# Reordering the edge stage of a one-block vision tower: seam loads, mode constants, layer-norm moments and token forming moved between steps and engines

## The chip, the cores and the metric

The kernel runs on one NeuronCore of a Trainium2 chip. The metric is the device time of one execution in microseconds (us), from start to end on that core. Lower is better. Median of three runs of the kernel before: 325.8 us (325.25 to 327.74).

The engines are TensorE (PE, matmuls; PEld is its weight load), VectorE (DVE), ScalarE (ACT), GpSimd (POOL) and SyncE (SP), which here issues DMAs. Each runs its own instruction list in order and waits on semaphores.

## The reference

Sixteen images of 3 x 256 x 256 go through one block.

```python
gray  = einsum('bchw,c->bhw', x, (0.2989, 0.587, 0.114))
edges = conv2d(gray, scharr, padding='SAME')           # two 3x3 filters
h     = sqrt(edges ** 2).sum(axis=1) / 2               # 16 x 256 x 256: 256 tokens of 256 channels
u     = layernorm(h)                                   # then once more inside, with gamma and beta
K     = einsum('hn,nl->lh', C, exp(Lambda[:, None] * arange(256))).real   # from 64 complex modes
h     = h + causal_convolution(u, K) + D * u           # written with FFTs
h     = h + ffn(layernorm(h))                          # 256 -> 1024 -> 256, ternary weights, 8-bit activations
```

## The kernel before

**Units.** A unit is two images times 128 of their 256 rows: rows on the 128 partitions, 2 x 256 columns. There are 16 units, and unit u holds token tiles 2u and 2u+1. The program has an edge stage (all 16 units), a convolution loop (`near`, `natural`, 16 groups of channels) and the feed-forward loop.

**One unit in the edge stage.** SP loads the three colours (`load_unit`, four slots, so unit u waits until unit u-4 has been turned to gray). ACT scales the red plane (`red`, L761). DVE adds green and blue (`to_gray`, L1330 and L1333). ACT rounds the gray to fp16 (`high_gray`, L769). POOL subtracts to get the fp16 rest (`low_gray`, L579). PE applies both filters as 18 banded matmuls of 128 x 512 (`edges`, L955). ACT takes absolute values out of PSUM (`magnitudes`, L779). DVE adds the two maps into `h` (`edge_sum`, L1338).

**Tokens.** Units form five groups (0 to 3, 4 to 7, 8 to 11, 12 to 13, 14 to 15). The one image row per group that needs gray rows of the other half (the seam) is computed apart and written into `h` by a small DMA (`patch`, L755). Then DVE takes `bn_stats` of each tile (`token_stats`, L1347) and works out mean and inverse root of the variance in a chain of small dependent operations (`token_scales`: `moment_steps` L339 to L345, `rsqrt_steps` L349 to L354, L1367). ACT scales each unit (`token`, L791) and rounds it to fp16 (L797); POOL subtracts to get the rest (`low_part`, L584); the last unit's scaling and rest are DVE's (`last_tokens`).

**Constants.** The convolution's taps come from 64 complex modes. POOL makes rates (`rates`), powers (`magnitudes`, L537) and factors (`factors`, `turned`); DVE makes angles, powers, a basis and the taps (`mode_angles`, `mode_powers`, `mode_basis`, `mode_matrices`, `mode_far`, `filter_taps`, `filter_parts`, `filter_states`); PE transposes and multiplies (L964, L981, L984, L969, L990, L992). The taps go to HBM (`filters`) and come back as Toeplitz blocks (`load_toeplitz`).

**Order.** Each engine runs a loop over steps k, written out by hand; all pieces above are put at fixed steps. At step k, DVE does `to_gray(k+2)`, `edge_sum(k-1)`, then extra pieces; ACT does `magnitudes(k-1)`, a `patch`, `red(k+3)`, `high_gray(k+2)`, `token(k-9)`; POOL does `low_gray(k+2)`, `low_part(k-9)`; PE does `edges(k)` and a constant piece. The gray parts have three slots. Whatever an engine waits for holds back all that stands behind it in its list. PE's largest-tap broadcast (`largest_tap`, L992) stands behind `edges(7)` and waits for DVE's `filter_parts` of step 8.

**After the edges.** PE runs `state(0)`, `state(1)`, `state(2)`; `state(i)` needs DVE's `state_products(i-1)`. Then `near(0)` starts the convolution loop, once all tokens are there.

Of the kernel before, what the change touches and what calls it, by code (L numbers as in the profile page):

```python
# [9 lines left out]
def build_vit_block(nc, x, scharr, gamma, beta, lam_re, lam_im, c_re, c_im, d_skip, w_gate, w_up, w_down, out):  # L10
# [30 lines left out]
    NG_A = len(GROUPS)  # L41
    FIRST = 4
# [31 lines left out]
    with ctx:  # L74
# [92 lines left out]
        he = work[:, 12 * L:12 * L + 2 * QW].rearrange("p (o w) -> p o w", o=2)  # L167
        kf = work[:, 3 * L:3 * L + CR * P].rearrange("p (c l) -> p c l", l=P)
# [18 lines left out]
        st = sb("st", [P, 8, 6], fp32)  # L187
        mv = sb("mv", [P, 2, 8], fp32)
        nr = sb("nr", [P, 2, 4, 8], fp32)
# [24 lines left out]
        s_seamx = sem("s_seamx")  # L214
        s_raw = [sem(f"s_raw{i}") for i in range(3)]
# [44 lines left out]
        s_nr = sem("s_nr")  # L260
        s_z = sem("s_z")
# [108 lines left out]
        def _(sp):  # L370
# [9 lines left out]
            def load_seam():  # L380

                for q in range(NQ):
# [43 lines left out]
            for u in range(UG):  # L426
                load_unit(u)
            load_small()
            load_seam()
            for u in range(UG, NU):  # L430
                load_unit(u)
                if u == 9:
                    sp.wait_ge(s_seam, 1)
                    sp.dma_start(seam_rows.rearrange("s b (q w) -> q (s b) w", q=NQ), he[:, 0, :]).then_inc(s_seamd, 16)
                if u == NU - 2:
                    sp.wait_ge(s_kpair, 1)
                    sp.dma_start(filters.rearrange("p l c e -> p (l c e)"), kpair.rearrange("p l c e -> p (l c e)")).then_inc(s_kd, 16)
# [4 lines left out]
            load_weights(0)  # L442
            for i in (TS - 2, TS - 1):
                load_toeplitz(i)
            for i in (1, 2):
                load_weights(i)
# [37 lines left out]
        def _(pool):  # L484
# [34 lines left out]
            def rates():  # L519

                pool.wait_ge(s_lam, 64)
# [49 lines left out]

            def clear(i):
# [13 lines left out]
            rates()  # L586
# [13 lines left out]
            magnitudes()  # L600
            low_gray(1)
            for k in range(NU + 9):
                if k + 2 < NU:
                    low_gray(k + 2)
                if k == 0:
                    factors()
                if k == 1:
                    turned()
                if k == 10:
# [3 lines left out]
                    pool.wait_ge(s_zlo, k - 9)  # L613
# [3 lines left out]
                if 9 <= k < NU + 8:  # L617
                    low_part(k - 9)
# [113 lines left out]
        def _(act):  # L732
            def load_lam():

                for i, vec in enumerate((lam_re, lam_im)):
                    for half in (0, N):
# [894 lines left out]
```

## Time and profile before

| | us |
|---|---|
| median of the runs | 325.8 |
| the profiled execution's own time | 325.21 |
| its span | 323.4 |
| TensorE busy | 234.4 (72%) |
| VectorE busy | 244.6 (76%) |
| ScalarE busy | 179.6 (56%) |
| GpSimd busy | 187.2 (58%) |

The profiled execution is 0.6 us below the median. The engines' shares are averages over three stages. In the trace the edge matmuls run from 17.46 to 101.84 us, the convolution loop starts at 130.09, and the feed-forward part follows at about 192 us.

### The profile page before, as it was taken

The numbers are of one execution on the slowest core, as the hardware profiler recorded it, in microseconds if no ns is written. First come the engines' busy times: TensorE is split into PE (matmuls) and PEld (weight loads), VectorE is DVE, ScalarE is ACT, GpSimd is POOL, SyncE is SP. The second block draws the span as 40 slices with busy tenths as digits, with TensorE's granted clock in tenths as the row PEclk, the third lists the DMA queues.
The fourth block names the chain that finished last, engine by engine and source line by source line (L and its number), as shares of the span: only waits on it lengthen the run. The fifth ranks groups of instructions, "written<-read, shape, count | busy, mean of one in ns | idle before, by whom it ended". The sixth has DMA issues, their size and how long they took to land.

```text
span 323.4 us, 5532 instructions
## 1 busy us (share of the span) xinstructions
PE 234.4 (72%) x1840; PEld 134.1 (41%) x1840; DVE 244.6 (76%) x509; ACT 179.6 (56%) x287; POOL 187.2 (58%) x291
## 2 busy tenths in 40 slices
PE   0089987289995232996979765757978978898984
PEld 0034342034442000774858651323634545455652
DVE  3773999977978995564644348897979997997993
ACT  4323515208769655139293832737678758758740
POOL 3694612113644455999875300467678588857871
PEclk9999999859999656999999995995999999999999
DMA  4918816549960970497999120032443744656677
GB/s 162 316 28 259 269 63 208 188 130 234 221 167 1 195 260 2 107 228 140 222 185 231 31 38 2 0 65 55 78 99 76 122 101 94 146 116 130 125 164 198
DMA packets 80551, 44.08 MB, mean 136 GB/s; under 512 B 44937, under 2 KB 80137, under 8 KB 80523
## 3 DMA queue, kind: packets, MB, share of 16 engines
q1 hardware_dynamic: 80196, 43.74, 57.5%
q8 instruction: 12, 0.20, 0.3%
q14 instruction: 13, 0.11, 0.1%
q10 hardware_dynamic: 330, 0.03, 0.1%
HBM read 29.31 MB, written 4.49 MB: 105 GB/s over the span
## 4 chain that ended last, share of the span: by engine, by line
DVE 36%; issue 15%; POOL 15%; PE 13%; SPq 8%; ACT 8%; DMA 3%; ACTq 0%; POOLq 0%; DVEq 0%
POOL toe L690 6%; PE psum L955 5%; DVE ptm L1539 4%; PE psum L1035 3%; DVE toe L1535 3%; SPq L388 3%; POOL h L706 3%; POOL fr L513 2%; DVE st L1347 2%; ACT img L802 2%; DVE gray_b L1330 2%; DVE gray_b L1333 2%; DVE h L1338 2%; DVE z L1394 2%; PE psum L1049 2%
## 5 line engine op out<-in xcount | busy, mean ns | idle before, releaser
L955 PE MATMUL psum<-mixed,bparts 128*128 128x512 f16 x288 | 68.6, 399 | 20.2 <-POOL mixed L579 19.7
L955 PEld LDWEIGHTS psum<-mixed,bparts 128*128 128x128 f16 x288 | 28.7, 101 | 58.3 <-issue 25.0
L690 POOL TENSOR_SCALAR toe<-toe,ptm 128x1024 f16<-128x1024 f32 x31 | 34.8, 1124 | 20.9 <-DVE ptm L1551 18.7
L888 ACT ACTIVATE raw<-psum,gsc 128x1024 f32<-128x1024 f32 x32 | 35.6, 1112 | 18.2 <-POOL gsc L683 7.8
L1535 DVE TENSOR_TENSOR toe<-psum,raw 128x1024 f32<-128x1024 f32 x30 | 36.5, 1218 | 9.8 <-ACT raw L888 9.3
L579 POOL TENSOR_TENSOR mixed<-gray_b,mixed 128x512 f16<-128x512 f32 x16 | 18.2, 1141 | 43.3 <-ACT mixed L769 43.2
L1095 PE MATMUL psum<-wgT,mixed 128*128 128x512 bf16 x128 | 34.8, 397 | 10.7 <-ACT mixed L876 10.5
L1452 DVE SCALAR_TENSOR_TENSOR h<-psum,ksc,h 128x512 f32<-128x512 f32 x16 | 15.9, 994 | 28.4 <-PE psum L1049 28.2
L1539 DVE TENSOR_REDUCE ptm<-toe 128x1 f32<-128x1024 f32 x30 | 36.3, 1211 | 0.5
L1095 PE MATMUL psum<-wuT,mixed 128*128 128x512 bf16 x128 | 34.6, 395 | 0.0
L1114 PE MATMUL psum<-wdT,toe 128*128 128x256 f16 x256 | 34.0, 277 | 0.0
L641 POOL TENSOR_TENSOR h<-h,bias 128x512 f32<-128x512 f32 x16 | 32.1, 2062 | 0.0
L584 POOL TENSOR_TENSOR zlo<-z,zhi 128x512 f16<-128x512 f32 x15 | 17.4, 1158 | 17.7 <-ACT zhi L797 17.7
L1035 PE MATMUL psum<-toe,zhi 128*32 128x128 f16 x448 | 26.8, 324 | 0.0
L1114 PEld LDWEIGHTS psum<-wdT,toe 128*128 128x128 f16 x256 | 25.5, 99 | 3.0
L1035 PEld LDWEIGHTS psum<-toe,zhi 128*32 128x32 f16 x448 | 23.7, 233 | 3.6 <-issue 3.5
L779 ACT ACTIVATE toe<-psum 128x1024 f32<-128x1024 f32 x16 | 16.2, 1013 | 12.9 <-PE psum L955 12.8
L1017 PE MATMUL psum<-zhi,state_w 128*128 128x512 f16 x16 | 7.0, 440 | 21.2 <-DVE img L1394 17.0
L1035 PE MATMUL psum<-toe,zlo 128*32 128x128 f16 x224 | 22.4, 318 | 0.0
L769 ACT ACTIVATE mixed<-gray_b 128x512 f16<-128x512 f32 x16 | 10.1, 630 | 21.4 <-DVE gray_b L1333 21.2
L1095 PEld LDWEIGHTS psum<-wgT,mixed 128*128 128x128 bf16 x128 | 11.8, 101 | 22.9 <-ACT mixed L876 14.0
L791 ACT ACTIVATE z<-h,nr 128x256 f32<-128x256 f32 x30 | 16.2, 588 | 8.0 <-DVE nr L1367 8.0
(228 smaller groups left out, 512.1 us busy)
## 6 DMA issues: line engine op xcount, KB each, us to landing
img<-in_x_dram SPq DMA_DIRECT2D x16, 768.0 KB, 6.2
toe<-filters SPq DMA_DIRECT2D x14, 512.0 KB, 6.6
out_dram<-h SPq DMA_DIRECT2D x32, 128.0 KB, 2.0
toe<-filters SPq DMA_DIRECT2D x14, 256.0 KB, 7.3
raw<-in_L_ffn_w_gate_dram SPq DMA_DIRECT2D x1, 1024.0 KB, 12.0
gray_b<-filters SPq DMA_DIRECT2D x2, 512.0 KB, 7.3
img<-in_L_ffn_w_up_dram SPq DMA_DIRECT2D x1, 1024.0 KB, 9.7
img<-in_L_ffn_w_down_dram SPq DMA_DIRECT2D x1, 1024.0 KB, 11.5
```

The costliest lines, as they stand in the source:

```text
L579: pool.tensor_tensor(gparts[:, u % PS, 1, :, 1:H + 1], gray[:, u % GS], gparts[:, u % PS, 0, :, 1:H + 1], op=ALU.subtract).then_inc(s_glo, 1)
L584: pool.tensor_tensor(zlo[:, tokens_of(u), :], z32[:, u % UG], zhi[:, tokens_of(u), :], op=ALU.subtract).then_inc(s_zlo, 1)
L641: pool.tensor_tensor(h[:, t, ch], h[:, t, ch], bias[:, s:s + 1, ch].broadcast_to((P, B, UC)), op=ALU.add).then_inc(s_hb, 1)
L690: pool.tensor_scalar(pq[:, n % QR, :], prod[:, n % PR, :], ptm[:, 2, n % TR:n % TR + 1], HMAGIC, op0=ALU.mult, op1=ALU.add).then_inc(s_pq, 1)
L779: nc.scalar.activation(maps[:, u % 2], psum[:, 2 * (u % 2):2 * (u % 2) + 2, :], ACT.Abs).then_inc(s_abs, 1)
L888: nc.scalar.activation(gate[:, c % 2].rearrange("p (j n) -> p j n", j=2), psum[:, 0:2, :], ACT.Silu, scale=gsc[:, 0, bass.ds(n, 1)]).then_ ...
L955: last = T.matmul(dst, bparts[:, bp, 3 * o + dx, :], gparts[:, u % PS, gp, :, dx:dx + H], start=(dx + i == 0), stop=(dx + i == 4))
L1035: last = T.matmul(psum[32 * j:32 * j + NT, 4 + g % 2, P * q:P * q + P], z[:, 0:NT, g * CG + c], blocks[:, c // CR, :, c % CR, e], start=(k ...
L1095: last = T.matmul(bank[b0 + j], xT[:, c % 2, k, :], w[:, k, IC // 2 * j:IC // 2 * (j + 1)], start=(k == 0), stop=(k == KC - 1))
L1114: last = T.matmul(dst, pT[:, c % QR, o, :], wdT[:, o, :], start=False, stop=(o == IC - 1))
L1535: V.tensor_tensor(prod[:, n % PR].rearrange("p (j n) -> p j n", j=2), psum[:, 2 + 2 * (n % 2):4 + 2 * (n % 2), :], gate[:, n % 2].rearrang ...
L1539: V.tensor_reduce(ptm[:, 0, n % TR:n % TR + 1], prod[:, n % PR, :], axis=AX.X, op=ALU.max, apply_absolute_value=True).then_inc(s_am, 1)
```

## The change

All edits are in the edge stage; the program from `near(0)` on is as before.

- SP: the mode rates' inputs are two loads behind unit 1 (before: four, issued by ACT). The seam rows come in 8 loads of all three colours, four behind unit 4 and four behind unit 5 (before: 24 loads of one colour, ahead of unit 4). Weight loads stand ahead of the taps' store or ahead of the last Toeplitz blocks.
- POOL: `rates` stands behind `low_gray(0)`; `magnitudes`, `factors`, `turned` at steps 1, 3, 4. Three of the five moment chains (`token_chain`, eight columns each) run here at steps 8, 11, 14, with a power instead of the Newton steps.
- DVE: the mode pieces stand at other steps, `filter_parts` is cut in two (steps 11 and 13), the seam's 18 tap passes become two products and two sums, the chains of groups 3 and 4 run in one go at steps 16 and 17, and `state_products(0)` follows `last_tokens`.
- PE: its constant pieces stand at steps 3, 6, 9, 10 and 12, the last cut off `largest_tap`.
- ACT: tokens are formed at steps 10 to 18 in lots of one to three; patches at steps 6, 9, 13, 15, 17.

```diff
+    CHAIN = 14
+    PATCH_AT = (6, 9, 13, 15, 17)
+    STATS_AT = {7: ((0, 0),), 8: ((0, 1),), 10: ((1, 0),), 11: ((1, 1),), 14: ((2, 0), (2, 1)), 16: ((3, 0), (3, 1)), 17: ((4, 0), (4, 1))}
+    CHAIN_AT = (8, 11, 14)
+    TOKENS_AT = {10: (0,), 11: (1,), 12: (2,), 13: (3, 4), 14: (5,), 15: (6, 7), 16: (8, 9), 17: (10, 11, 12), 18: (13, 14, 15)}
...
# SP
-                        for c in range(CH):
-                            sp.dma_start(seam_x[p:p + B, c, :, at:at + hi - lo], x[:, c, P - 2 + r:P + 1 + r, lo:hi]).then_inc(s_seamx, 16)
+                        sp.dma_start(seam_x[p:p + B, :, :, at:at + hi - lo], x[:, :, P - 2 + r:P + 1 + r, lo:hi]).then_inc(s_seamx, 16)
...
-            for u in range(UG):
+            for u in range(2):
+                load_unit(u)
+            load_lam()
+            for u in range(2, UG):
                 load_unit(u)
             load_small()
-            load_seam()
             for u in range(UG, NU):
                 load_unit(u)
-                if u == 9:
+                if u < UG + 2:
+                    load_seam(range(2 * (u - UG), 2 * (u - UG) + 2))
+                if u == 10:
...
# POOL
+            def token_chain(g):
+                pool.wait_ge(s_st, 2 * (g + 1))
+                v, y, t, d = (nr[:, g % 3, i, :] for i in range(4))
+                me, se, mo, so = (st[:, g % 2, :, i] for i in (1, 2, 4, 5))
+                factor = (1.0 + EPS) / ZS ** 2
+                tt(v, se, so, ALU.add)
+                tt(d, me, mo, ALU.subtract)
+                tt(t, me, mo, ALU.add)
+                ts(v, v, factor / H, (EPS / ZS) ** 2, ALU.mult, ALU.add)
+                tt(d, d, d, ALU.mult)
+                ts(d, d, factor / 4, None, ALU.mult)
+                tt(v, v, d, ALU.add)
+                tt(y, v, half_power[:, :], ALU.pow)
+                tt(d, y, y, ALU.mult)
+                tt(d, d, v, ALU.mult)
+                ts(d, d, -0.5, 1.5, ALU.mult, ALU.add)
+                tt(y, y, d, ALU.mult)
+                ts(t, t, -0.5, None, ALU.mult)
+                pool.tensor_tensor(d, t, y, op=ALU.mult).then_inc(s_nrp, 1)
...
             low_gray(0)
-            magnitudes()
+            pool.wait_ge(s_glo, 1)
+            rates()
             low_gray(1)
-            for k in range(NU + 9):
+            for k in range(TAIL):
                 if k + 2 < NU:
                     low_gray(k + 2)
-                if k == 0:
+                if k == 1:
+                    magnitudes()
+                if k == 3:
                     factors()
-                if k == 1:
+                if k == 4:
                     turned()
-                if k == 10:
+                if k in CHAIN_AT:
+                    token_chain(CHAIN_AT.index(k))
+                if k == 13:
...
-                if 9 <= k < NU + 8:
-                    low_part(k - 9)
+                for u in TOKENS_AT.get(k, ()):
+                    if u < NU - 1:
+                        low_part(u)
...
# PE: steps 2, 4, 6, 7 become 3, 6, 9, 10; the broadcast (L992) is a piece of its own at step 12
# DVE
+            def seam_taps():
+                for o in range(2):
+                    tap = taps[:, 9 * o:9 * o + 9].rearrange("p (a y x) -> p a y x", a=1, y=3).broadcast_to((P, QW, 3, 3))
+                    src = bass.AP(ge.tensor, ge.offset, [ge.ap[0], [1, QW], [QW + 2, 3], [1, 3]])
+                    V.tensor_tensor(seam_p[o], src, tap, op=ALU.mult).then_inc(s_seamp, 1)
+                dve.wait_ge(s_seamp, 2)
+                for o in range(2):
+                    ins = V.tensor_reduce(he[:, o, :], seam_p[o], axis=AX.XY, op=ALU.add)
+                link(ins)
...
                 if k == 0:
+                    mode_angles()
+                if k == 2:
                     mode_powers()
-                if k == 2:
+                if k == 3:
                     seam_gray()
-                    seam_taps(0)
-                if k == 3:
+                if k == 4:
+                    seam_taps()
+                    seam_sum()
+                if k == 5:
                     mode_basis()
                     mode_matrices()
...
+                if k == 7:
                     mode_far()
+                if k == 8:
                     filter_taps()
+                if k == 10:
                     state_weights()
+                if k == 11:
+                    filter_largest()
+                if k == 13:
                     filter_parts()
+                if k == 14:
                     filter_states()
...
+                for g, half in STATS_AT.get(k, ()):
+                    token_stats(g, half)
+                if k == 16:
+                    token_scales(NG_P)
+                if k == 17:
+                    token_scales(NG_P + 1)
             last_tokens()
+            state_products(0)
             state_products(1)
```

## Rows read from the trace of the kernel before

**Rows 1.** Windows: stretch, length, engines' busy us (instructions), TensorE clock, DMA share, GB/s.

```profile
8.49:104.54 96.05, 71.56 (x306) 31.28 (x306) 78.31 (x204) 47.04 (x73) 43.00 (x66) 0.95 0.64 174
17.46:101.84 84.38, 71.56 (x306) 31.26 (x306) 68.99 (x177) 40.53 (x62) 34.95 (x45) 0.94 0.62 169
66.86:73.80 6.94, 6.94 (x20) 2.50 (x20) 4.74 (x17) 0.00 (x0) 0.07 (x1) 0.58 0.47 153
101.84:130.09 28.25, 7.22 (x18) 1.99 (x18) 22.99 (x73) 16.65 (x28) 14.64 (x13) 0.65 0.47 131
117.12:119.86 2.74, 2.74 (x6) 0.73 (x6) 2.60 (x11) 2.02 (x4) 1.76 (x2) 0.50 0.61 241
```

**Rows 2.** Timeline of PE, 0 to 140 us: start, us, instructions, idle before and releaser.

```profile
17.46 13.86 PE L955 MATMUL psum<-mixed,bparts 128*128 128x512 f16 x54 [17.46 <-POOL mixed L579]
...
66.28 0.58 PE L992 MATMUL psum<-ksc,ones 1*128 1x1 f32 x2 [7.87 <-DVE ksc L1308]
...
97.77 4.07 PE L955 MATMUL psum<-mixed,bparts 128*128 128x512 f16 x18 [0.55 <-ACT toe L779]
...
130.09 0.42 PE L1035 MATMUL psum<-toe,zhi 128*32 128x128 f16 x4
```

**Rows 3.** Waits, 0 to 131 us: who waited for whom, us in total, times, longest.

```profile
ACT z L791 <- DVE nr L1367: 8.0, 3, 3.5
...
ACT gray_b L761 <- DMA seam_rows<-toe: 6.2, 1, 6.2
...
PE psum L981 <- DVE ccTb L1197: 1.6, 1, 1.6
```

**Rows 4.** The seam loads by source line: duration in ns, first and last start.

```profile
L388 SPq DMA_DIRECT2D toe<-in_x_dram x24: 424/425/434, 13.6 to 24.4; - x24
```

**Rows 5.** The page's costliest groups: busy us, mean ns of one, idle before them.

```profile
L779 ACT ACTIVATE toe<-psum 128x1024 f32<-128x1024 f32 x16 | 16.2, 1013 | 12.9 <-PE psum L955 12.8
```

**Rows 6.** Timeline of POOL, 0 to 140 us.

```profile
9.66 0.33 POOL L510 TENSOR_SCALAR sm<-sm 128x2 f32<-128x2 f32 x1 [5.93 <-DMA sm<-in_L_attn_LI_dram]
...
16.19 1.13 POOL L579 TENSOR_TENSOR mixed<-gray_b,mixed 128x512 f16<-128x512 f32 x1
...
23.45 1.24 POOL L513 TENSOR_TENSOR sm<-sm 128x1 f32<-128x1 f32 x2
...
53.04 1.13 POOL L579 TENSOR_TENSOR mixed<-gray_b,mixed 128x512 f16<-128x512 f32 x1 [7.01 <-ACT mixed L769]
```

**Rows 7.** Timeline of POOL, 198 to 246 us: first operation of a moment chain, first behind it.

```profile
216.56 0.21 POOL L513 TENSOR_TENSOR fr<-fst 128x8 f32<-128x8 f32 x1
...
221.84 2.35 POOL L690 TENSOR_SCALAR toe<-toe,ptm 128x1024 f16<-128x1024 f32 x2 [0.20 <-POOL fr L513]
```

**Rows 8.** Timeline of DVE, 0 to 140 us.

```profile
44.56 3.80 DVE L1176 SCALAR_TENSOR_TENSOR toe<-toe,taps 128x64 f32<-128x64 f32 x12
...
53.20 1.51 DVE L1333 SCALAR_TENSOR_TENSOR gray_b<-img,gray_b 128x512 f32<-128x512 f32 x1
54.64 0.68 DVE L1338 TENSOR_TENSOR h<-toe 128x512 f32<-128x512 f32 x1
...
58.38 0.67 DVE L1330 SCALAR_TENSOR_TENSOR gray_b<-img,gray_b 128x512 f32<-128x512 f32 x1
...
107.62 1.41 DVE L1347 BATCH_NORM_STATS2 st<-h 128x6 f32<-128x256 f32 x4
...
115.78 1.29 DVE L1394 TENSOR_TENSOR img<-psum,state_c 128x512 f32<-128x512 f32 x2
...
126.09 1.27 DVE L1394 TENSOR_TENSOR img<-psum,state_c 128x512 f32<-128x512 f32 x2
```

**Rows 9.** Timeline of ACT, 0 to 140 us.

```profile
9.94 0.64 ACT L769 ACTIVATE mixed<-gray_b 128x512 f16<-128x512 f32 x1 [0.49 <-DVE gray_b L1333]
...
107.62 1.09 ACT L791 ACTIVATE z<-h,nr 128x256 f32<-128x256 f32 x2 [3.09 <-DVE nr L1367]
...
109.28 1.07 ACT L791 ACTIVATE z<-h,nr 128x256 f32<-128x256 f32 x2
```

More of the change, by code:

```diff
@@ L167, in build_vit_block @@
         he = work[:, 12 * L:12 * L + 2 * QW].rearrange("p (o w) -> p o w", o=2)
+        seam_p = [work[:, at:at + 9 * QW].rearrange("p (w y x) -> p w y x", w=QW, y=3) for at in (13 * L, 8 * L)]
         kf = work[:, 3 * L:3 * L + CR * P].rearrange("p (c l) -> p c l", l=P)
@@ L378, in load_unit, with load_seam @@
                 sp.dma_start(img_u[:, u % UG].rearrange("p b c w -> p (b c) w"), view[u % (NU // 2), u // (NU // 2)]).then_inc(s_img[u % UG], 16)
-            def load_seam():
-                for q in range(NQ):
+            def load_seam(quarters):
+                for q in quarters:
                     lo, hi = max(QW * q - 1, 0), min(QW * q + QW + 1, H)
@@ L732, in _ @@
         def _(act):
-            def load_lam():
-                for i, vec in enumerate((lam_re, lam_im)):
-                    for half in (0, N):
-                        act.dma_start(sm[half:half + N, i:i + 1], vec.rearrange("(n a) -> n a", a=1)).then_inc(s_lam, 16)
             def band_first():
@@ L812, in _ @@
             red(1)
-            act.wait_ge(s_angle, 1)
-            nc.scalar.activation(ang[:, 3], ang[:, 2], ACT.Sin).then_inc(s_sin, 1)
             high_gray(1)
             red(2)
-            for k in range(NU + 9):
+            for k in range(TAIL):
                 if 1 <= k <= NU:
                     magnitudes(k - 1)
-                for g, (a, b) in enumerate(GROUPS):
-                    if k == b + 1:
-                        patch(g)
+                if k in PATCH_AT:
+                    patch(PATCH_AT.index(k))
+                if k == 1:
+                    act.wait_ge(s_angle, 1)
+                    nc.scalar.activation(ang[:, 3], ang[:, 2], ACT.Sin).then_inc(s_sin, 1)
                 if k + 3 < NU:
@@ L826, in _ @@
                     high_gray(k + 2)
-                if k >= 9:
-                    token(k - 9)
+                for u in TOKENS_AT.get(k, ()):
+                    token(u)
             def evict(g):
@@ L1166, in seam_gray @@
                                                 op0=ALU.mult, op1=ALU.add))
-            def seam_taps(y):
-                for dx in range(3):
-                    for o in range(2):
-                        tap = taps[:, 9 * o + 3 * y + dx:9 * o + 3 * y + dx + 1]
-                        if y == dx == 0:
-                            ins = V.tensor_scalar(he[:, o, :], ge[:, 0, 0:QW], tap, None, ALU.mult)
-                        else:
-                            ins = V.scalar_tensor_tensor(out=he[:, o, :], in0=ge[:, y, dx:dx + QW], scalar=tap, in1=he[:, o, :],
-                                                         op0=ALU.mult, op1=ALU.add)
-                    link(ins)
+            def seam_taps():
[7 more added lines that the diff above has]
+                link(ins)
             def seam_sum():
@@ L1330, in to_gray @@
                 V.scalar_tensor_tensor(out=dst, in0=img_u[:, q, :, 1, :], scalar=GRAY[1] * XS, in1=dst, op0=ALU.mult, op1=ALU.add).then_inc(s_g1, 1)
-                next(between, None)
                 dve.wait_ge(s_g1, u + 1)
@@ L1339, in edge_sum, with token_stats @@
                                 op=ALU.add).then_inc(s_h, 1)
-            def token_stats(g, first):
+            def token_stats(g, half):
                 a, b = GROUPS[g]
-                half = b - a
-                if first:
+                count = b - a
+                if half == 0:
                     dve.wait_ge(s_patch[g], 16)
-                for i in range(0 if first else half, half if first else 2 * half):
-                    ins = V.bn_stats(st[:, i, :], h[:, 2 * a + i, :])
+                    if g >= 2:
+                        dve.wait_ge(s_nrp, min(g - 1, NG_P))
+                for i in range(count * half, count * half + count):
+                    ins = V.bn_stats(st[:, g % 2, i, :], h[:, 2 * a + i, :])
                 ins.then_inc(s_st, 1)
```

117 lines of the change are left out of this document (51 added, 66 removed).

## The prediction

> **What bounds the kernel now.** I read the windows first, to see whether any engine is full in the edge stage. From the first edge matmul (17.46) to the last (101.84) TensorE is busy 71.6 of 84.4 us and DVE 69.0 [rows 1]: neither is full, so the order of the work sets the time. Next comes TensorE's timeline, for when it starts and where it stops [rows 2]. It waits 17.46 us for the first `low_gray`, stops 7.87 us for the largest tap's broadcast, and then runs `edges(8)` at a granted clock of 0.58 (half rate, 1.2 GHz, for nearly all of it), taking 6.94 us [rows 1, 2] where a unit at 2.4 GHz takes 4.07. The waits say who made the others late: ACT sat 6.2 us in the first patch behind the seam's store, and 8.0 us in three waits for DVE's moment chains [rows 3]. The last stretch, from the last edge matmul to `near(0)`, is 28.25 us with TensorE busy 7.2 and DVE 23.0 [rows 1]: there DVE's chains, ACT's tokens and `state(1)`, `state(2)` follow each other. From `near(0)` on no line changes, so what the change gains or loses is the shift of `near(0)`, now at 130.09 [rows 2]. I count E, the end of `edges(15)` (101.84 now), and the tail from E to `near(0)` (28.25 now).
>
> **1. An earlier start.** `rates` waits 5.93 us for its inputs and begins at 9.66; `low_gray(0)` stands behind it and begins at 16.19 [rows 6]. Its own input was ready at 9.94 + 0.64 = 10.58 [rows 9]. With `rates` and its two loads out of the way it runs 10.6 to 11.8, and TensorE starts at about 11.8 instead of 17.46: 5.7 us. The fills that GpSimd does between the two lie within 9.66 to 16.19 and so take at most 6.5 us; from 9.66 - 5.93 = 3.73, where its wait began, they end by 10.3. `rates` moves behind `low_gray(0)` and delays `low_gray(1)`; that has 4 us, one unit's matmuls. ACT loses four DMA issues ahead of its first work, SP gains two, which put off units 2 and 3 by two issues (0.43 us each, rows 4); TensorE needs unit 2 only at about 20.
>
> **2. TensorE's floor.** Its 71.6 us of busy time hold the slow `edges(8)`; at 4.07 that unit gives back 2.9 [rows 1, 2], which leaves 68.7. If nothing made it wait, E would be 11.8 + 68.7 = 80.5. The half clock is gone only if the 7.87 us stop is: the broadcast now stands at step 12, and the tap it needs comes from DVE's step 11, a unit earlier. That stop I cost at nothing; the cover is that one unit (4.07) less eviction and edge sum (1.01 in rows 5, 0.68 in rows 8).
>
> **3. Loads.** The 24 seam loads kept SP from 13.6 to 24.8 [rows 4] ahead of unit 4. Eight loads behind units 4 and 5 put off units 5 and 6 by 4 x 0.47 = 1.9 us each, bounded above by three times that if a load of three colours costs like three loads of one; both lie behind the matmuls of units 0 to 3, 16 us. Their store now follows unit 10, and the patch step 6, so the 6.2 us wait goes: nothing, up to 2 us if the store is late. What is late next is the chain of mode pieces.
>
> **4. What still stops TensorE.** Two places. (a) `filter_products` waits for DVE's step 5 as it waited before: 1.6 us [rows 3], I take 1.5. (b) GpSimd's first moment chain, at its step 8, stands ahead of `low_gray(11)` and waits for DVE's statistics of step 8; behind it on GpSimd stand `low_gray(11)` and all later ones, and TensorE waits for those. From the end of `edges(7)`: eviction 1.0 [rows 5]; edge sum, filter taps and statistics 54.64 to 58.38 = 3.7 [rows 8]; the chain, 13 operations on eight columns in 216.56 to 221.84 = 5.3 [rows 7], 5.6 for 14; `low_gray` 1.1 [rows 6]. That is 11.4, and `edges(11)` wants it after 3 x 4.07 = 12.2. So 0.8 us of cover, and DVE is often later than its earliest: steps 2 to 5 hold more than a unit's time. I take a 2 us stop, and 0.5 for other small ones. The second chain (step 11) has no filter taps ahead of it: nothing. Bounds for (a) and (b) together: 0 (DVE in step) and 10 (3 for the products, and 7 where the chain's operations are held as below). E = 80.5 + 1.5 + 2.5 = 84.5, between 80.5 and 90.5.
>
> **5. DVE's load.** 78.3 us busy from 8.49 to 104.54 [rows 1]. Three chains leave it; the one after 107.62 + 1.41 runs to 115.78, 6.7 us, with GpSimd busy beside it [rows 8]. At some 4.5 on average (an estimate, between that and half of it) they are 13.5. The seam's 12 passes took 3.80 [rows 8], so 18 cost 5.7; two products and two sums of 576 elements at a little over 0.67 for 512 [rows 8] are 3.0. That leaves 62 us in the 77 from 8.5 to E: not the bound by itself. What speaks against more room is in two rows: a gray pass of 0.69 that began at 53.20 took 1.51 and ended 0.54 after GpSimd's pass of 53.04 to 54.17 [rows 6, 8]. It waited that pass out. It goes the other way too: two GpSimd operations at 23.45 took 1.24 where such an operation takes 0.21 [rows 6, 7]. This holding is in the 78.3 already.
>
> The Trainium skill, SBUF — State Buffer, section "Who interferes with whom", has the rule: a VectorE instruction with two SBUF inputs and a GpSimd instruction that reads SBUF exclude each other, and the later one blocks fully. The two rows agree. By this rule chains on GpSimd beside a crowded DVE can cost far more than 5.6; that is the third rival. The skill's GPSIMD Engine Reference, section "Engine selection", also gives elementwise work to VectorE because GpSimd is about twice as slow; here GpSimd's 5.3 us chain stands against 6.7 measured on DVE, so the trace does not bear that price out.
>
> **6. The tail.** Start from 28.25. The three waits of ACT for the chains go: -8.0 [rows 3]. One token fewer is left after E: -1.65, the pace of 107.62 to 109.28 [rows 9]. GpSimd's third chain (step 14, statistics of eight tiles ahead of it) ends about 2.8 after E, while ACT could take token 8 at E + 1.0: +1.8. DVE's chain of group 3 starts behind `edge_sum(15)` and four statistics, at E + 3.2, and takes 6.7 as before; then 1.4 of statistics and the chain of group 4 at 4.7 (estimate, two thirds, as fewer GpSimd passes run beside it): E + 16.0. ACT would be ready for token 14 at E + 2.8 + 6 x 1.65 + a patch = E + 12.9: +3.1. And `state_products(0)` now comes last: behind it `state(1)` at half clock, 2.74 [rows 1], and half of the next products, 0.65 of 1.27 [rows 8], join the path, because TensorE runs `state(1)`, `state(2)` in order: +3.4, or +2.0 if the clock is full. Sum 26.9, say 27; bounds 24 (chains never late) and 30 (both chains at 6.7, denser GpSimd passes). Toeplitz loads wait for the taps, which DVE now makes at step 13, about 4 us behind `edges(12)`, at 76: 35 us ahead of `near(0)`, which hides them.
>
> **Sum.** `near(0)` at 84.5 + 27 = 111.5, 18.6 earlier. The profiled execution of 325.2 becomes 306.6; the median stands 0.6 above it: **307 us**.
>
> **Rivals.** *TensorE flat out*: no stop at all, E = 80.5, tail 25: `near(0)` 105.5, 301 us. For it: every constant piece got a step of cover. Against: 0.8 us of cover at the chain. *GpSimd stops the matmuls twice*: both early chains are late by 3 to 4 each and the tail is 30: E = 91, `near(0)` 121, 317 us. For it: one list for chains and `low_gray`. *Chains held by DVE (slower than before)*: each of 14 operations waits out a DVE pass, 0.69, so a chain costs 5.6 + 9.7; the first two stop TensorE by about 9 each, the clock falls to half for the unit behind each stop (2.9 each, as after the 7.87 us stop), and the third delays token 8 by 9.7: 18 + 5.8 + 9.7 = 33.5, less the forecast's gain of 18.6: 15 slower, 340 us. It decides from 18.6 / 33.5 of that, some 0.38 us held per operation. Against: the chain at 216.56 ran undisturbed beside a busy DVE [rows 7]; for it: the 1.24 at 23.45. *The stage hides nothing*: the start's 5.7 us are given back at the constants' chain (angles now wait for later `rates`) and the tail gains nothing: 325 us, within 1%. For it: mode pieces moved one to three steps later, so the taps come later than now.
>
> **How the numbers follow.** Forecast (302 to 313) 0.55; flat out (301 or less) 0.15; two stops (313 to 321) 0.18; within 1% 0.06; held chains 0.06. About 1% is what a measurement here can tell from no change. Faster by over 1%: 0.55 + 0.15 + 0.18 = 0.88; same 0.06; slower 0.06. The range takes the bounds of E and tail: 80.5 + 24 gives 300, 90.5 + 30 gives 316, and half of the second rival reaches 318: 300 to 318.
>
> **What would show it.** Right: first edge matmul near 11.8; no idle of TensorE over 3 us before the last edge matmul, granted clock 1.00 through all units; E near 84.5; ACT never waiting for the seam's store; `state(1)`, `state(2)` behind the last products, `near(0)` near 111.5, and the stretch from there unchanged (195 us). Wrong: chains on GpSimd longer than 8 us; `low_gray(11)` or (14) ending after the matmuls before them; a late unit 5; a tail over 30; or a convolution loop that starts before its Toeplitz blocks have landed.

## The result, and the profile after

The changed kernel takes **318.05 us** (317.05 to 320.0, four runs) against 325.94 (325.25 to 327.74) for the kernel before on the same chip: ratio 0.9753, 95% interval 0.9709 to 0.9798. The forecast was 307 (range 300 to 318): of the 18.6 us that it expected to gain, about 8 came. Of e5's four runs the table further down leaves out a slow one (320.65 us, 1.6% above the fastest). The profiled execution took 317.05 us, span 315.2. `near(0)` starts at 121.91 in place of 130.09 [rows 2]: 8.2 us earlier, and so is the end of the span (323.4 to 315.2). From `near(0)` on nothing changed; all of it is in the edge stage.

TensorE's timeline of the kernel after, as in [rows 2]; a bracket holds the idle time before and who ended it.

```profile
10.90 17.47 PE L995 MATMUL psum<-mixed,bparts 128*128 128x512 f16 x72 [10.90 <-POOL mixed L618]
...
39.57 4.08 PE L995 MATMUL psum<-mixed,bparts 128*128 128x512 f16 x18 [2.74 <-POOL mixed L618]
46.09 0.71 PE L1021 MATMUL psum<-toe,ccT 128*128 128x128 f32 x4 [2.43 <-DVE ccTb L1241]
...
47.50 11.88 PE L995 MATMUL psum<-mixed,bparts 128*128 128x512 f16 x54
...
59.32 4.07 PE L995 MATMUL psum<-mixed,bparts 128*128 128x512 f16 x18
...
69.56 9.36 PE L995 MATMUL psum<-mixed,bparts 128*128 128x512 f16 x36 [6.06 <-POOL mixed L618]
...
84.42 7.99 PE L995 MATMUL psum<-mixed,bparts 128*128 128x512 f16 x36 [1.18 <-POOL mixed L618]
...
121.91 0.41 PE L1080 MATMUL psum<-toe,zhi 128*32 128x128 f16 x4
```

TensorE starts 6.6 us earlier, and the 7.87 us stop for the broadcast is gone. In its place stand four stops: before `edges(6)` (2.74), before the filter products (2.43), before `edges(11)` (6.06) and before `edges(14)` (1.18), 12.4 us in all, three of them ended by a `low_gray` (L618) on GpSimd. E, the end of `edges(15)`, is 84.42 + 7.99 = 92.41, and the tail from there to `near(0)` is 29.5. The kernel before had as much idle time among its matmuls, 84.38 - 71.56 = 12.8 us [rows 1], so the stops changed place and hardly shrank. E moved by 9.4: 6.6 from the start, 2.5 from the unit that had run at the lower clock, 0.4 from the stops. The tail gave 1.2 of it back.

GpSimd's timeline shows what stood ahead of those `low_gray`: the last operations of `factors`, and the first chain.

```profile
31.25 0.25 POOL L527 TENSOR_SCALAR sm<-base 128x1 f32<-128x1 f32 x1
...
35.94 1.91 POOL L530 TENSOR_TENSOR sm<-sm 128x1 f32<-128x1 f32 x6
37.93 1.59 POOL L618 TENSOR_TENSOR mixed<-gray_b,mixed 128x512 f16<-128x512 f32 x1
...
59.96 1.92 POOL L530 TENSOR_TENSOR nr<-st 128x8 f32<-128x8 f32 x3 [1.95 <-DVE st L1395]
...
68.22 0.20 POOL L609 TENSOR_TENSOR nr<-nr 128x8 f32<-128x8 f32 x1
68.38 2.21 POOL L618 TENSOR_TENSOR mixed<-gray_b,mixed 128x512 f16<-128x512 f32 x2
...
91.82 0.77 POOL L530 TENSOR_TENSOR nr<-st 128x8 f32<-128x8 f32 x3
...
97.71 7.99 POOL L623 TENSOR_TENSOR zlo<-z,zhi 128x512 f16<-128x512 f32 x7
```

`factors` holds the list for 6.6 us ahead of `low_gray(6)`. The first chain waits 1.95 us for DVE's statistics, runs from 59.96 to 68.38 (8.4 us), and then two `low_gray` leave back to back: the second had been waiting too. The same chain, run third from 91.82 to 97.71, takes 5.9.

DVE's timeline, at the first statistics and in the tail: the chain of group 3 (96.63 to 105.9).

```profile
42.19 1.33 DVE L1299 TENSOR_TENSOR toe<-ft,E 128x256 f32<-128x256 f32 x1 [2.12 <-POOL ft L587]
...
58.48 1.39 DVE L1395 BATCH_NORM_STATS2 st<-h 128x6 f32<-128x256 f32 x4
...
97.67 0.16 DVE L360 TENSOR_TENSOR nr<-nri 128x4 f32<-128x4 f32 x1
97.87 1.01 DVE L361 SCALAR_TENSOR_TENSOR nr<-nr 128x4 f32<-128x4 f32 x1
98.91 1.08 DVE L362 SCALAR_TENSOR_TENSOR nr<-nr,nri 128x4 f32<-128x4 f32 x1
...
105.95 1.40 DVE L1395 BATCH_NORM_STATS2 st<-h 128x6 f32<-128x256 f32 x4
```

After its wait for `turned` at 42.19 DVE is busy 17.25 of the 17.68 us until the statistics end at 59.87. In the tail an operation on four columns that takes 0.16 takes 1.01 to 1.08 as soon as GpSimd runs seven low parts in a row (7.99 / 7 = 1.14 each, from 97.71).

The waits up to 123 us (who for whom, us in total, times, longest), against [rows 3]:

```profile
ACT z L832 <- POOL nr L609: 8.7, 2, 4.6
...
ACT z L832 <- DVE nr L1417: 4.3, 2, 2.9
```

ACT's wait for the seam's store (6.2) is gone, but its waits for chains grew from 8.0 to 13.0. The windows, with the columns of [rows 1]:

```profile
10.90:92.41 81.51, 69.09 (x306) 30.62 (x306) 65.37 (x142) 43.40 (x69) 53.32 (x86) 0.96 0.60 171
69.56:78.92 9.36, 9.36 (x37) 3.82 (x37) 6.02 (x12) 7.86 (x13) 7.61 (x11) 0.85 0.00 0
92.41:121.91 29.50, 6.85 (x18) 1.97 (x18) 21.68 (x51) 15.37 (x26) 22.21 (x28) 0.60 0.85 191
116.99:119.72 2.73, 2.73 (x6) 0.73 (x6) 0.69 (x1) 0.00 (x0) 2.65 (x4) 0.50 0.00 0
```

Behind the 6.06 us stop the granted clock is 0.85, and 36 matmuls take 9.36 in place of 7.99. GpSimd is busy 53.3 us of 81.5 where it had 35.0 of 84.4 [rows 1].

### The profile page after: what moved, and what is told of

Its sections match the earlier page's. It is cut to its first block, busy times and chain, and to the rows that moved or that the text cites. A ratio compares the mean times of both kernels' runs of the same rounds, so it can differ in the third digit from the quotient of the medians.

```text
span 315.2 us, 5479 instructions
## 1 busy us (share of the span) xinstructions
PE 233.4 (74%) x1840; PEld 133.6 (42%) x1840; DVE 237.5 (75%) x439; ACT 179.4 (57%) x287; POOL 206.1 (65%) x333
## 4 chain that ended last, share of the span: by engine, by line
DVE 27%; POOL 27%; issue 16%; PE 12%; ACT 6%; DMA 5%; SPq 5%; POOLq 0%; DVEq 0%; ACTq 0%
POOL toe L734 6%; PE psum L1080 4%; POOL fr L530 3%; POOL nr L530 3%; POOL h L750 3%; DVE ptm L1580 3%; ACT img L843 2%; DMA img<-in_x_dram 2%; DMA h<-seam_rows 2%; DVE st L1395 2%; DVE toe L1576 2%; DVE z L1443 2%; POOL mixed L618 2%; PE psum L1094 2%; POOL sm L530 2%
## 5 line engine op out<-in xcount | busy, mean ns | idle before, releaser
L995 PE MATMUL psum<-mixed,bparts 128*128 128x512 f16 x288 | 66.8, 392 | 20.9 <-POOL mixed L618 20.9
L1140 PE MATMUL psum<-wgT,mixed 128*128 128x512 bf16 x128 | 36.4, 411 | 10.3 <-ACT mixed L916 10.2
L1140 PE MATMUL psum<-wuT,mixed 128*128 128x512 bf16 x128 | 36.2, 409 | 0.0
L618 POOL TENSOR_TENSOR mixed<-gray_b,mixed 128x512 f16<-128x512 f32 x16 | 19.8, 1240 | 23.6 <-ACT mixed L807 23.4
L1159 PE MATMUL psum<-wdT,toe 128*128 128x256 f16 x256 | 33.2, 273 | 0.0
L685 POOL TENSOR_TENSOR h<-h,bias 128x512 f32<-128x512 f32 x16 | 29.9, 2016 | 0.0
L875 ACT ACTIVATE mixed<-psum 128x512 f32<-128x512 f32 x16 | 9.2, 598 | 22.1 <-PE psum L1080 22.1
L623 POOL TENSOR_TENSOR zlo<-z,zhi 128x512 f16<-128x512 f32 x15 | 17.7, 1196 | 6.2 <-ACT zhi L838 6.0
L1384 DVE TENSOR_TENSOR h<-toe 128x512 f32<-128x512 f32 x16 | 13.5, 844 | 10.8 <-ACT toe L817 10.8
```

What stands on the lines that cost most here:

```text
L618: pool.tensor_tensor(gparts[:, u % PS, 1, :, 1:H + 1], gray[:, u % GS], gparts[:, u % PS, 0, :, 1:H + 1], op=ALU.subtract).then_inc(s_glo, 1)
L623: pool.tensor_tensor(zlo[:, tokens_of(u), :], z32[:, u % UG], zhi[:, tokens_of(u), :], op=ALU.subtract).then_inc(s_zlo, 1)
L685: pool.tensor_tensor(h[:, t, ch], h[:, t, ch], bias[:, s:s + 1, ch].broadcast_to((P, B, UC)), op=ALU.add).then_inc(s_hb, 1)
L995: last = T.matmul(dst, bparts[:, bp, 3 * o + dx, :], gparts[:, u % PS, gp, :, dx:dx + H], start=(dx + i == 0), stop=(dx + i == 4))
L1140: last = T.matmul(bank[b0 + j], xT[:, c % 2, k, :], w[:, k, IC // 2 * j:IC // 2 * (j + 1)], start=(k == 0), stop=(k == KC - 1))
L1159: last = T.matmul(dst, pT[:, c % QR, o, :], wdT[:, o, :], start=False, stop=(o == IC - 1))
```

## The experiments

Each ratio is to the kernel before, timed on the same chip, with its 95% interval; E and `near(0)` are from the profiled execution.

| run | us | ratio | E | `near(0)` |
|---|---|---|---|---|
| after the change | 318.05 | 0.975 (0.971 to 0.980) | 92.4 | 121.9 |
| e1_chains_dve | 321.19 | 0.986 (0.980 to 0.992) | 96.9 | 126.3 |
| e2_chain_fills | 310.66 | 0.955 (0.950 to 0.959) | 86.9 | 115.6 |
| e3_rates_first | 320.15 | 0.985 (0.980 to 0.990) | 93.6 | 124.0 |
| e4_products_early | 317.12 | 0.975 (0.970 to 0.981) | 94.6 | 122.4 |
| e5_chain_halves | 316.12 | 0.965 (0.956 to 0.975) | 92.9 | 122.3 |
| e6_factors_split | 320.11 | 0.978 (0.971 to 0.986) | 94.3 | 124.7 |
| e7_low_fills | 319.45 | 0.975 (0.967 to 0.983) | 94.8 | 122.9 |
| e8_one_last_chain | 318.96 | 0.977 (0.968 to 0.986) | 94.5 | 123.0 |
| e9_constants_later | 317.85 | 0.977 (0.972 to 0.982) | 89.7 | 123.1 |
| e10_rebalanced | 311.65 | 0.958 (0.952 to 0.963) | 85.6 | 116.2 |
| e11_rebalanced_tail | 311.88 | 0.958 (0.953 to 0.962) | 92.5 | 111.4 |
| e12_tail_only | 316.06 | 0.971 (0.967 to 0.974) | 94.0 | 115.1 |
| e13_all_lists | 309.96 | 0.952 (0.947 to 0.958) | 86.0 | 112.3 |
| e14_no_guard | 309.80 | 0.952 (0.947 to 0.956) | 84.8 | 112.8 |

E differs between executions of the same early code: the stop before `edges(6)` was 2.74 in the profile above and 4.1 to 4.2, with a slow unit (5.8 to 6.5) behind it, in those of e4, e5, e7, e8 and e9. So the times carry the verdicts, and E is read with its stops.

**Where the chains stand.** First the chains' place (e1) and their existence (e2).

```diff
# e1: all five chains on DVE, steps 9, 12, 15, 16, 17; none in GpSimd's list
-    CHAIN_AT = (8, 11, 14)
+    CHAIN_AT = ()
+    DVE_AT = {9: 0, 12: 1, 15: 2, 16: 3, 17: 4}
# e2: token_chain's 14 operations become
+                link(pool.memset(y, 1.0))
+                pool.memset(d, 0.0).then_inc(s_nrp, 1)
```

> The changed kernel with the three moment chains back on DVE (groups 0, 1, 2 at DVE's steps 9, 12, 15), all else as changed. Theory (GpSimd's list: the 6.06 us stop of TensorE at edges(11) is the first chain standing ahead of low_gray(11)): the stop goes, edges(11) follows edges(10) within 1 us, the last edge matmul ends near 85 instead of 92.4, time 309 to 312 us. Rival (DVE is the bound; its list is full once it carries the chains): the last edge matmul ends at 92 to 96, time 317 to 322 us.

> The changed kernel with each of GpSimd's three chains reduced to two fills of eight columns; the moments of twelve units are left out. Theory (GpSimd's list): about the most that the chains' time on GpSimd can be worth, last edge matmul near 84, tail 1 to 2.5 us shorter as token 8 no longer waits, time 306 to 309 us. Rival (DVE's statistics are late themselves, and the wait for them stops TensorE whatever the chain costs): the stop at edges(11) stays at 2 to 3 us, time 312 to 315 us.

e1's stop before `edges(11)` was gone, but new ones came further on, ended by ACT; TensorE's timeline of e1:

```profile
72.76 4.07 PE L1000 MATMUL psum<-mixed,bparts 128*128 128x512 f16 x18 [2.92 <-ACT toe L825]
...
90.48 6.45 PE L1000 MATMUL psum<-mixed,bparts 128*128 128x512 f16 x18 [4.40 <-ACT toe L825]
```

ACT's magnitudes stood behind gray passes that DVE made late, behind its own chains (3.9 to 4.9 us each). The kernel became 1% slower than the change (321.2, in the rival's 317 to 322): GpSimd is the better place, though not a free one. Of e2, TensorE's timeline:

```profile
41.12 5.76 PE L981 MATMUL psum<-mixed,bparts 128*128 128x512 f16 x18 [3.98 <-POOL mixed L604]
...
65.01 7.98 PE L981 MATMUL psum<-mixed,bparts 128*128 128x512 f16 x36
...
82.84 4.07 PE L981 MATMUL psum<-mixed,bparts 128*128 128x512 f16 x18 [0.65 <-ACT toe L803]
```

No stop before `edges(11)`, E 86.9, 310.7 us, between theory and rival: the three chains, with what they hold up on DVE, cost some 7 us where they stand (7.4 by the two medians), about two thirds of the 11 that the forecast lacked. What remains is the early stop.

**The early start and the last products.**

```diff
# e3
+            rates()
             low_gray(0)
-            pool.wait_ge(s_glo, 1)
-            rates()
# e4: in last_tokens, between the token and its low part; no longer behind it
+                state_products(0)
```

> The changed kernel with the mode rates ahead of low_gray(0) again on GpSimd. TensorE starts 3 to 4 us later (near 14). Theory (the end of the edges is set by the constants' chain through power, factors, basis, taps and the first moment chain, which starts at unit 4's landing and not at TensorE's start): time within 1 us of the changed kernel, 317 to 319 us. Rival (an earlier start is worth itself at the end, as forecast): 3 to 4 us longer, 321 to 322 us.

> The changed kernel with state_products(0) between the two operations of last_tokens, where DVE waits 1.5 us for ACT. Theory (state(1) at half clock stands on the path behind the last products): near(0) 2 to 3 us earlier, time 315 to 316 us. Rival (GpSimd's fills and bias sums set when the convolution loop gets its state sums): no change, 317.5 to 318.5 us.

In e3 TensorE started at 13.88, 3.0 us later, and the stop before `edges(11)` shrank from 6.06 to 4.53, that before `edges(14)` from 1.18 to 0.15: E moved by 1.2, the time by 2.1, between the two expectations. An early start is worth less than its length as long as a later stop takes it up. In e4 the tail was 27.8 in place of 29.5, but this execution's front was 2.2 later and the time did not move: no verdict on a difference of this size.

**The two long pieces in GpSimd's list.**

```diff
# e5: seven operations of a chain at GpSimd's step k, seven behind the next low_gray; tokens 0 and 1 a step later
-    CHAIN_AT = (8, 11, 14)
+    CHAIN_AT, CHAIN_AT2 = (8, 11, 14), (9, 12, 14)
# e6: POOL factors 3, residues 4, turned 5; DVE mode_basis 6; PE filter_products 7
+            def residues():                # the last eight of factors' operations
...
```

> Each GpSimd moment chain is cut after its seventh operation: the first half stays at GpSimd's step, the second goes behind the next unit's low_gray (steps 9 and 12; the third chain stays whole), and the first three tokens are formed one step later on ACT. Nothing is left out. Theory (a whole chain between two low_gray stops the matmuls): the stop of 6.06 us before edges(11) falls below 1, that of 1.18 before edges(14) goes, the unit behind runs at full clock (1.2): E 92.4 becomes 84 to 86, time 310 to 312. Rival (the matmuls wait there for ACT and DVE, and the chain is only the last to come): the stop comes back one or two units later, E 90 to 92, time 316 to 318.

> GpSimd's mode factors (6.6 us in one piece between low_gray(5) and low_gray(6)) are cut in two: eight operations at step 3, the other eight at step 4, the turned modes at step 5, and DVE's mode basis and TensorE's filter products one step later (6 and 7). Nothing is left out. Theory (the early stops come from that one piece in GpSimd's list): the gap of 2.74 us before edges(6) and the 2.43 before the products fall to 1 or less together, E 92.4 becomes 88 to 89, time 313 to 315. Rival (the stop at edges(11) is set by DVE's and GpSimd's own pace and takes up what is won before): that stop grows by as much, E stays within 1 us, time 317 to 318.

e5: the stop before `edges(11)` fell to 1.90, and stops of 0.71 and 2.30 came before `edges(12)` and `edges(15)`; GpSimd was now busy nearly without a gap from 71 to 91. The stop came back one and four units later, as the rival said, and the time is at most about 1% better than the change: the intervals (0.956 to 0.975, and 0.971 to 0.980) overlap. e6 fell to its rival: the stop before `edges(6)` fell to 1.02, with no slow unit behind it, but 1.81 came before `edges(7)` and 2.02 before the products. `edges(11)` waited 7.23 and started at 71.91, because the first chain still began at 62.30, when DVE's statistics let it, and DVE's packed stretch itself began later, at 47.26, behind `turned`. So what set `edges(11)` was not TensorE's pace but DVE's arrival at the statistics.

**What holds DVE in the tail.**

```diff
# e7: low_part(u) for u >= 5
+                    pool.memset(zlo[:, tokens_of(u), :], 0.0).then_inc(s_zlo, 1)
# e8
-    GROUPS = ((0, 4), (4, 8), (8, 12), (12, 14), (14, 16))
+    GROUPS = ((0, 4), (4, 8), (8, 12), (12, 16))
...
# and with it one patch, 8 statistics, one DVE chain at step 16
```

> The low parts of units 5 to 14 are written as one fill each in place of a subtraction, so that GpSimd writes them without reading SBUF; the fp16 rests of these units are left out (zero). Theory (DVE's two-input operations and GpSimd's passes keep each other out, so that the chain on DVE advances by one operation for each GpSimd pass): the chain of group 3, 9.3 us in the kernel after the change, falls to 3.5 to 5, the tail from 29.5 to about 25, E stays, time 312 to 314. Rival (the chain on DVE is slow by itself, or the tokens on ACT set the tail): the chain stays above 8 or the tail stays within 1.5 us of 29.5, time 316 to 318.

> The last two token groups (units 12 and 13, 14 and 15) become one group of four units: one patch, eight statistics and one moment chain of eight columns on DVE at step 16 in place of two chains of four. Nothing is left out. Theory (the two DVE chains, 9.3 and 4.8 us, set the tail): statistics end about 6.5 to 7 us behind the last edge matmul, the chain, still beside GpSimd's low parts, takes 5 to 9, ends 12 to 16 behind it in place of 19.8: tail 24 to 27 in place of 29.5, time 312 to 315. Rival (the third chain on GpSimd and the tokens on ACT set the tail): tail 29 to 30, time 316.5 to 318.5.

DVE's timeline of e7, the same chain: its slowest operation, its last one, and the next statistics.

```profile
99.08 0.33 DVE L357 TENSOR_SCALAR nri<-nr 128x4 int32<-128x4 int32 x1
...
101.21 0.16 DVE L1420 SCALAR_TENSOR_TENSOR nr<-nr 128x4 f32<-128x4 f32 x1
...
108.00 1.41 DVE L1398 BATCH_NORM_STATS2 st<-h 128x6 f32<-128x256 f32 x4 [6.62 <-DMA h<-seam_rows]
```

With GpSimd writing only, the chain takes 3.1 us (98.27 to 101.37) in place of 9.3: the holding is shown. But the tail shrank only to 28.0, and the time stayed. DVE then waited 6.62 us for the last patch, which ACT issues behind tokens 8 and 9 (101.78 here) and which lands beside SP's Toeplitz and weight loads. e8 issued it earlier, at 96.61, and DVE still waited for it until 103.85 (tail 28.5). Both theories were wrong, because two things of nearly equal length lie side by side, and taking away either shows next to nothing.

**DVE's packed stretch.**

```diff
# e9, steps: mode_far 7->9, filter_taps 8->10, state_weights 10->11, filter_largest 11->12, filter_parts 13->14
#     PE powers_transposed 9->10, largest_tap 10->11, largest_spread 12->13; GpSimd's two late clears 13->15
```

> Only constant pieces move, none is left out: on DVE mode_far goes from step 7 to 9, filter_taps from 8 to 10, state_weights to 11, filter_largest to 12, filter_parts to 14; on TensorE the powers, the largest tap and its broadcast go to 10, 11 and 13; GpSimd's two late clears to step 15. The chains stay whole, where they are. Theory (DVE, packed without a gap from the mode basis at 42 us to the second statistics at 60, makes the first chain start late): the first chain starts some 2 to 4 us earlier against edges(7), the stop before edges(11) falls from 6.06 to 2 to 4, E from 92.4 to 89 to 91, time 314 to 316. Rival (the chain's own length alone makes the stop): the stop stays at 5.5 to 6.5, time 317 to 319.

TensorE's timeline of e9, then GpSimd's (the chain's first and last operation):

```profile
49.55 15.79 PE L995 MATMUL psum<-mixed,bparts 128*128 128x512 f16 x72
66.15 4.08 PE L995 MATMUL psum<-mixed,bparts 128*128 128x512 f16 x18 [0.70 <-POOL mixed L618]
```

```profile
57.95 1.92 POOL L530 TENSOR_TENSOR nr<-st 128x8 f32<-128x8 f32 x3
...
64.80 0.20 POOL L609 TENSOR_TENSOR nr<-nr 128x8 f32<-128x8 f32 x1
```

With `mode_far` and `filter_taps` (some 4 us) out of DVE's way the chain starts without a wait and takes 7.05, and the stop falls from 6.06 to 0.70, more than the theory said. The one before `edges(14)`, behind the second chain, grew from 1.18 to 3.26. The time did not follow: `filter_parts` now stood ahead of the third group's statistics, the third chain waited 4.24 for them, and DVE 10.25 for the last patch; the tail grew to 33.4. What the front won, the tail gave back.

**Together.** e10 moves all at once, e11 adds a new tail, e12 has that tail alone, e13 and e14 mend what e11's trace showed.

```diff
# e10: e6's factors; DVE basis 7, far 9, taps 10, weights and largest 12, parts and states 15; PE products 8, powers and tap 11, spread 13
#      chain 0 in halves on POOL (8, 9), chain 1 on DVE (13), chain 2 on POOL (14), e8's last group, e4's products
# tail of e11 and e12
+            sp.wait_ge(s_patch[NG_A - 1], 16)          # ahead of the Toeplitz loads
...
+                    if u == 9:
+                        pool.wait_ge(s_nr, CHAIN)      # low parts from unit 9 on behind DVE's last chain
...
             state_products(0)
             state_products(1)
             last_tokens()                              # was ahead of both
# e13: chain 1's second half behind low_gray(15), low parts 1 to 3 behind it, chain 2 on DVE (14),
#      clears ahead of low parts 4 and 8 (were behind 9 and 14); e14: without the wait at u == 9
```

> Nothing is left out; what the earlier runs pointed to, together: GpSimd's mode factors in three pieces (steps 3, 4, 5), mode basis at DVE's step 7 and filter products at TensorE's 8, the other constant pieces one to two steps later, the first chain in halves on both sides of low_gray(11), the second chain on DVE behind the last gray pass (step 13), the third on GpSimd, the last two groups joined (one patch at step 16, one DVE chain), state_products(0) between the two parts of the last token. Theory (stops come from long pieces in GpSimd's list and from DVE's packed stretch, the tail from two late chains): no stop over 2 us, E 85 to 89, tail 25 to 28, near(0) 111 to 116, time 306 to 311. Rival (each stop only moves to the next late engine, as in the runs before): E 91 to 94, tail 28 to 30, time 315 to 318.

> Nothing is left out. The rebalanced kernel with all three GpSimd chains in halves (steps 8 and 9, 11 and 12, 14), filter_parts back at DVE's step 13, and a new tail: low parts of step 14 ahead of the third chain, low parts from unit 9 on behind DVE's one chain for units 12 to 15, Toeplitz loads behind the last patch, state_products(0) and (1) ahead of the last token. Theory (the tail is set by the last patch, by DVE's chain held by GpSimd's low parts, and by state(1), state(2) coming last): E 85 to 88, tail 20 to 24, time 301 to 306. Rival (ACT's tokens at 1.65 us each and a full DVE set the end, whatever the order): tail 27 or more, time 309 to 312.

> Nothing is left out. The kernel after the change with the new tail alone (low parts of step 14 ahead of the third chain, low parts from unit 9 on behind DVE's chain, the last two groups joined with one patch at step 16, Toeplitz loads behind that patch, state_products(0) and (1) ahead of the last token). Theory: E stays at 92 to 94; patch within 3 us, the chain of eight columns 4 to 5, ACT's tokens end 17 behind E: tail 20 to 23 in place of 29.5, time 308 to 312. Rival (Toeplitz loads, put off by some 6 us, or ACT's tokens become the bound): tail 26 or more, or a convolution stretch longer by as much, time 315 to 318.

> Nothing is left out. Against the run with the new tail and rebalanced front: the second chain's second half stands behind low_gray(15), low parts 1 to 3 behind that, the third chain goes to DVE (step 14), GpSimd's clears stand ahead of low parts 4 and 8 in place of behind the last one. Theory (what is left of the missing gain sits in GpSimd's list: low_gray(15), the third chain and the clears and sums behind the last low part): no stop before edges(15), E 85 to 87, near(0) 105 to 108, time 302 to 306. Rival (DVE and ACT have no more room): E 88 to 92 or near(0) 110 or later, time 309 to 312.

> As the run before (all lists), nothing left out, but GpSimd's low parts from unit 9 on no longer wait for DVE's last chain. Theory (DVE's operations advance one per GpSimd pass when the two run together): the last chain, of eight columns, takes 6 to 9 us in place of 3.5 to 4.5, time 0 to 3 us above that run. Rival (the wait costs as much as it saves): the time is within 1 us of it or below.

e10 reached E 85.6 with stops of 2.14 at most and 311.7 us, just above its theory's 306 to 311. Its tail was 30.6: GpSimd's low parts held the last chain (97.00 to 105.5), and on ACT tokens 6 and 7 held the last magnitudes (90.70, 5.1 behind E). e11's tail was 18.9, but `low_gray(15)` came behind low parts (a stop of 3.62, E 92.5), and its time, 311.9, is the rival's. e12 had a tail of 21.1, as expected, yet won only 2.0 us of time, as its rival said: `near(0)` ran 6.8 earlier, but the second `near` only 2.4 (123.30 against 125.73), since GpSimd's state sums stood behind the last low parts and clears. e13's E and tail are better than the change's together (86.0 and 26.3), while the stretch from `near(0)` to the span's end is longer (196.2 us, against 193.3). TensorE's timeline of e13:

```profile
45.37 4.08 PE L1014 MATMUL psum<-mixed,bparts 128*128 128x512 f16 x18 [2.15 <-POOL mixed L634]
...
72.80 4.07 PE L1014 MATMUL psum<-mixed,bparts 128*128 128x512 f16 x18 [0.50 <-ACT toe L839]
78.04 7.97 PE L1014 MATMUL psum<-mixed,bparts 128*128 128x512 f16 x36 [0.86 <-POOL mixed L634]
```

Its E is the theory's, but `near(0)` at 112.3 and 310.0 us are the rival's (110 or later, 309 to 312): the third chain, on DVE beside low parts, took 9.1. e14 went to its rival: its time is e13's within the intervals, its last chain took 5.3 in place of 3.0, and what the wait saved there it cost elsewhere. e13 and e14 are some 8 us faster than the change, and their intervals (0.947 to 0.958) lie clear of its own (0.971 to 0.980).

## Why the prediction missed

What came was the rival "GpSimd stops the matmuls twice" (E 91, `near(0)` 121, 317 us; measured 92.4, 121.9 and 317.05 in the profiled execution). The working had called it a stop of 2 us and given the rival a chance of 0.18. The rival's sum fits better than its parts: it had both chains late by 3 to 4 each, and they came to 6.06 and 1.18, with 2.74 for a piece that it did not name. Two of the prediction's signs of being wrong were seen, a chain on GpSimd of over 8 us and `low_gray(11)` and (14) behind the matmuls before them. By its steps:

1. **Start: right.** 10.90, forecast 11.8 (+0.9 gained). e3 shows that much of it was taken up by the stop behind it.
2. **Floor: right.** 69.09 us busy, forecast 68.7. The broadcast's stop went, as said.
3. **Loads: right.** No wait of TensorE for a unit, none of ACT for the seam's store. The four seam loads behind each of units 4 and 5 held SP for 3.45 and 2.51 us, not 1.9, within the bound given. (The profiles of e6, e8, e11 and e12 show 0.2 to 0.8 before `edges(3)`, ended by `low_gray`.)
4. **Stops: the step that failed.** Forecast 4.0 in all, measured 12.4, and that is all of E's miss: -0.9 + 0.4 + 8.4 = 7.9 = 92.4 - 84.5. In 4(b) the path from the end of `edges(7)` (47.50 + 11.88 / 3 = 51.5) to the end of `low_gray(11)` (69.5) was costed at 11.4 and took 18.0. Two terms were mis-sized. DVE's part up to the statistics was 4.7 with the eviction and took 8.4 (59.87 - 51.5): it was summed as if DVE came to step 8 free, while it ran packed from its wait for `turned` on. The chain was 5.6 and took 8.4. e9 puts the first right (4.4 against 4.7) and the stop falls to 0.70; e2 takes away the second, and the stop is gone. "The second chain: nothing" was 1.18, the products' 1.5 were 2.43. And `factors`, moved to step 3 as one piece ahead of `low_gray(6)`, was not priced at all: 2.74, and 4.1 in other profiles. The trace of the kernel before had its price: fifteen operations from 21.64 to 27.06, 5.4 us. GpSimd's timeline there, its first and last:

```profile
21.64 0.25 POOL L510 TENSOR_SCALAR sm<-base 128x1 f32<-128x1 f32 x1
...
25.52 1.54 POOL L513 TENSOR_TENSOR sm<-sm 128x1 f32<-128x1 f32 x6
```

5. **DVE's load: a mean hid it.** 62 us of work in 77 (76 by its own E) is about true (65.4 in 81.5) and says nothing of the 17.7 us from 42.19 to 59.87 in which it had no slack, just ahead of the statistics that GpSimd's list waits for.
6. **Tail: mis-sized by 2.5** (29.5, forecast 27). The third GpSimd chain ended 5.3 behind E, not 2.8; the chain of group 3 took 9.3, not 6.7; that of group 4 4.8, as said (4.7); `state(1)` at half clock (0.50, 2.73 us) came as said. e7 shows that the 9.3 alone did not set the tail: the last patch, whose 6.2 us to landing there no step of the working held, was nearly as late.

The holding itself was argued from [rows 6, 8] and then costed at nothing in the sum, since the chain of [rows 7] ran undisturbed. That row was the wrong neighbour. The working calls DVE busy beside it (216.56 to 221.84), but DVE sat idle for 2.30 of these 5.3 us, and the pass behind that wait reads PSUM. DVE's timeline of the kernel before:

```profile
220.27 1.23 DVE L1535 TENSOR_TENSOR toe<-psum,raw 128x1024 f32<-128x1024 f32 x1 [2.30 <-ACT raw L888]
```

The chain beside a crowded DVE took 8.4 and 7.65, the third 5.9, with DVE busy for 3.0 of them. The rival "held by DVE" (15.3 per chain) was too dear, because only some operations meet a pass. On DVE's side, e7's chain fell from 9.3 to 3.1 with GpSimd's reads replaced by writes. The rule in the Trainium skill, SBUF — State Buffer, section "Who interferes with whom", agrees: it sets a VectorE instruction with two SBUF inputs against a GpSimd instruction that reads SBUF, "not with one that only writes it".

The prediction also compared GpSimd's 5.3 with DVE's 6.7 and concluded that GpSimd is no slower. But that 6.7 was held too: hardly held, DVE's eight-column chain takes 3.4 in e8 (106.59 to 109.98), GpSimd's 5.9, a ratio of 1.7. The lists differ (17 operations against 14 with a power), so this is not a price per operation. It is near what the Trainium skill, GPSIMD Engine Reference, section "Engine selection", says of elementwise operations with two inputs (about twice as slow).

So the work that was moved stayed on the path: it turned into waits at new places. The forecast's E of 84.5 and `near(0)` of 111.5 are nearly what e13 and e14 show once the lists are in order (86.0 and 112.3, 84.8 and 112.8). What keeps these at 310 in place of 307 is `near(0)`, later by 0.8 and 1.3, and the stretch from there on, longer by 2.9 and 0.9. In e13 TensorE's weight loads wait 1.9 us there for Toeplitz blocks, which that kernel loads later; in e14 and after the change none waits for one. That could make up most of e13's 2.9; no run tests it, and e14's 0.9 stays open.

## What to carry to other kernels

When a serial piece moves onto an engine that also feeds the bottleneck, price the whole stretch between two of its feeding operations: when the inputs really come (run the other engine's list from its last wait, not from its step), the piece itself at its held price, and the slack of that one stretch. Cut such a piece so that each part fits the slack. When removing a delay shows nothing, look for an equal one beside it before calling it free: here chain and patch, front and tail each hid the other.

## What the hardware showed unexpectedly

- DVE's operations on four columns took 0.16 us alone and 1.01 to 1.08 while GpSimd ran passes of 1.14 back to back: nearly one DVE operation per GpSimd pass. GpSimd's power operation on eight columns took 1.66 to 2.20.
- A patch of 4 or 8 KB landed 6 to 7 us after its issue beside SP's Toeplitz and weight loads (101.78 to 108.00 in e7, 96.61 to 103.85 in e8), and 1.6 with those put behind it (95.86 to 97.50 in e13).
- Behind a stop of 2.74 us a unit took 4.08 at a granted clock of 1.00 (after the change); behind stops of 3.9 to 4.2 it took 5.8 to 6.8 at 0.59 to 0.70 (e1, e2, e4, e5, e7). But behind 2.30 it took 5.67 at 0.71 (`edges(15)` in e5), and behind 2.15 two units took 9.66 at 0.82 in e14 and 4.08 each at 1.00 in e13. So the length of the last stop does not by itself tell what clock follows.
